# Routing a second expert layer inside the attention stage before it: scattered token rows, routing by pairs of images, places summed on TensorE, semaphores cleared in a later block

## The chip, the cores and the metric

One core of one Trainium2 chip runs the whole program, once per execution. The metric is the device time of one execution in microseconds (us). TensorE is called PE, VectorE DVE, ScalarE ACT, GpSimd POOL, and SyncE SP; DVE, ACT and POOL each take their own instructions strictly in the order written.

## The reference

The input is 16 images of 128 channels by 16 x 16 pixels. Two convolution layers come first. Then each image becomes 256 tokens of 128 channels (4096 tokens in all), and four layers are added to the tokens one after the other:

```
t = t + softmax_attention(layernorm(t))       # 8 heads of 16
t = t + experts_1(layernorm(t))               # 8 experts, hidden size 256, best 2 per token
t = t + linear_attention(layernorm(t))        # elu + 1 features, 8 heads
t = t + experts_2(layernorm(t))               # 8 experts, hidden size 512, best 2 per token
```

An expert layer computes 8 logits for each token, picks the two largest, weighs them by a softmax of the two, and sends the token through those two experts only (silu(x W) * (x V), then W2).

## The kernel before

The stages run one after the other, each a block of five instruction streams: `adaptive_conv`, `box_conv`, `softmax_attention`, a block that clears semaphores (`clear_semaphores`, L139 to L148), `experts` for the first layer (tag d, L2085), `linear_attention` (L1331), `route` (L1832) and `experts` for the second layer (tag f). A block begins when all engines have left the block ahead of it.

Both expert layers sort the (token, expert) pairs into 71 tiles of 128 rows, each tile of one expert. They do it in two ways.

**The first layer is routed by scattered rows** (class `Routing`, from L1610), inside `softmax_attention`, image by image. DVE finds the best two experts (`choose`, L1733), PE counts with two small products how many rows each expert has ahead of a token (`count`, L1750), DVE adds the counts to running bases and reads each token's slot (`places`, L1760), SP copies the image's tokens into a row buffer (`tokens_to_rows`, L1724), DVE adds the normalisation statistics (`statistics_to_rows`, L1714), and POOL writes the rows to DRAM by four indirect DMAs of 128 rows each (`scatter`, L1776, the DMA on L1789). There are two row buffers, so image n waits for the rows of image n - 2. The lists of tiles (`tables`, L1793) come at the end, and SP blanks the end of each expert's region with eight DMAs (`clear_ends`, L1686). `experts` then loads each tile with one plain DMA by SP.

**The second layer is routed afterwards**, in the block `route`, for all 4096 tokens at once: normalisation, choice, counting, a scan over tiles, one-hot products that invert the list, all in a chain between DVE, ACT and PE. `experts` then gathers each tile by an indirect DMA of POOL (L2186) and scatters its results by another (L2193).

**Linear attention** is a software pipeline over the 16 images (`pipeline`, L112). Each engine has a list of parts with lags: in step s a part with lag d works on image s - d, and the parts of one step run in the order of the list. On DVE (L1538 to L1607) the order is shifts (-2), features (0), sums (1), normalise (2), combine_first and moments (-4), statistics (4). `combine_first` (L1555) adds the results of the first expert layer to the tokens. POOL does one addition per image, tokens plus heads (L1418). PE makes the logits of the second layer with lag 6, and ACT copies them out.

`softmax_attention` is written out as one period per image: in period n POOL splits the queries and keys of image n + 2 and scatters image n - 2; DVE takes row maxima (L1158), the places of image n - 2 and the choice of image n - 1.

In `clear_semaphores` POOL alone works, and the block is opened without the argument that leaves out POOL's drain at its end, which all other blocks have:

```python
    with nc.Block() as block:
        @block.gpsimd
        def _(pool):
            nc.gpsimd.sem_clear(range(numbers[0], numbers[-1] + 1))
```

Of the kernel before, what the change touches and what calls it, by code (L numbers as in the profile page):

```python
# [28 lines left out]
P = 128  # L29
# [135 lines left out]
def adaptive_conv(nc, top, x_dram, cw_dram, cb_dram, fuse_dram, ab_dram, fb_dram, taps_dram, scal_dram,  # L165
                  router_drams, wo_T_dram, bo_dram, routing, split, w_out_dram):
# [9 lines left out]
    with ExitStack() as ctx:  # L176
# [81 lines left out]
        def _(pool):  # L258
# [14 lines left out]
            step(nc.gpsimd.memset(routing.blank[:], 0))  # L273
            nc.gpsimd.memset(routing.blank[:, C:C + 1], Routing.NOWHERE).then_inc(blank_ready, 1)
# [3 lines left out]
            routing.constants(nc.gpsimd, step)  # L278
# [427 lines left out]
def softmax_attention(nc, top, weights, routing):  # L706
# [8 lines left out]
    with ExitStack() as ctx:  # L715
# [64 lines left out]
        @block.sync  # L780
        def _(sp):
            for n in range(N):
                routing.tokens_to_rows(sp, n, tok_ready)
            nc.disable_value_cache = True
            routing.clear_ends(sp)
            nc.disable_value_cache = False

        @block.gpsimd
        def _(pool):
# [43 lines left out]
        def _(act):  # L833
# [100 lines left out]
            routing.rstds(act, N - 1)  # L934
            routing.ratios(act)

        @block.tensor
        def _(pe):
# [27 lines left out]
            def project_v(m, b):  # L966
                pe.wait_ge(xT_ready, m + 1)
                if m >= 4:
                    pe.wait_ge(routing.count_read, m - 3)
# [108 lines left out]
            def period(n, b, known):  # L1078
# [23 lines left out]
                if image_exists(known, -2):  # L1102
                    pe.wait_ge(v_ready, images_up_to(n + 2, known))
                    pe.wait_ge(xT_ready, images_up_to(n + 3, known))
                    routing.count(pe, n - 2, COUNT)
# [18 lines left out]
            routing.count(pe, N - 2, COUNT)  # L1124
# [3 lines left out]
            routing.count(pe, N - 1, COUNT)  # L1128

        @block.vector  # L1130
        def _(dve):
# [53 lines left out]
            def statistics(n):  # L1185
                dve.wait_ge(tok_ready, n + 1)
                step(token_statistics(nc, top, n))

            def choose(n):
                routing.moments(dve, step, n)  # L1190
                routing.choose(dve, step, n, top.logits[:, 2 * n:2 * n + 2, :], top.bo_router[:])

# [10 lines left out]
            def period(n, b, known):  # L1203
# [15 lines left out]
                if image_exists(known, -2):  # L1219
                    routing.places(dve, step, n - 2, COUNT)  # L1220
# [13 lines left out]
            routing.places(dve, step, N - 2, COUNT)  # L1234
            normalise(N - 1)
            add_output(N - 1)
            statistics(N - 1)
            choose(N - 1)
            routing.statistics_to_rows(dve, N - 1)
            routing.places(dve, step, N - 1, COUNT)  # L1240
# [14 lines left out]
class Tables:  # L1255


    def __init__(self, nc, k, tag):
        self.weight = k.sb(f"{tag}_weight", [P, Moe.TOP, TILES])
        self.scattered = [k.kept_sem(f"{tag}_scattered{b}") for b in range(2)]  # L1260
        self.cleared = k.kept_sem(f"{tag}_cleared")


class Moe:
# [5 lines left out]
    def __init__(self, nc, k, hidden, tag, streamed):  # L1270
        self.F = hidden
        self.tag = tag
        self.streamed = streamed
        self.w_high, self.w_low = (k.sb(f"{tag}_{s}", [P, self.E, 2 * hidden], F32R) for s in ("w_high", "w_low"))
        if streamed is None:
            self.xn_dram = nc.dram_tensor(f"{tag}_normed", [TOK, C], F32, kind="Internal").ap()
            self.weight = k.sb(f"{tag}_weight", [P, Moe.TOP, TILES])
        else:
            self.weight, self.scattered, self.cleared = streamed.weight, streamed.scattered, streamed.cleared
        self.y_dram = nc.dram_tensor(f"{tag}_results", [TOK * self.TOP, C], F32, kind="Internal").ap()  # L1280

    def allocate_lists(self, k):
# [3 lines left out]
        if self.streamed is None:  # L1286
            self.gather = k.sb(f"{tag}_gather", [P, self.SLOT_TILES], U32)
            self.scatter = k.sb(f"{tag}_scatter", [P, self.SLOT_TILES], U32)
        else:
            self.block = k.sb(f"{tag}_block", [P, self.SLOT_TILES], I32)  # L1290
            self.best = k.sb(f"{tag}_best", [P, TILES, 8])
# [40 lines left out]
def linear_attention(nc, top, wq_dram, wkv_dram, first):  # L1332
# [9 lines left out]
    with ExitStack() as ctx:  # L1342
# [22 lines left out]
        w_in, chain_pool, own_ready, ones_ready = (  # L1365
            k.sem(f"e_{s}") for s in ("w_in", "chain_pool", "own_rd", "ones_rd"))
# [18 lines left out]
        SUM = lambda b: ps[:, 4 * b + 3, 2 * AW:3 * AW]  # L1385

# [3 lines left out]
        def _(sp):  # L1390
# [10 lines left out]
            for n in range(1, N):  # L1401
                load(n)

        @block.gpsimd
        def _(pool):
# [8 lines left out]
            nc.gpsimd.memset(top.pool_scratch[:], 0.0).then_inc(own_ready, 1)  # L1414
            for n in range(N):
                pool.wait_ge(heads_ready, n + 3)
                t = T[:, 2 * n:2 * n + 2, :]
                nc.gpsimd.tensor_tensor(t, t, heads[:, n % 2], ALU.add).then_inc(tok_ready, 1)  # L1418

        @block.scalar  # L1420
        def _(act):
# [47 lines left out]
            def logits(at, first, last):  # L1469
# [3 lines left out]

            pipeline(act, [(-1, transposed), (0, parts), (-2, normed), (-3, rstds), (6, logits),
                           (5, tokens_transposed)], N, 2)

        @block.tensor
        def _(pe):
# [21 lines left out]
            def sum_tokens(at, first, last):  # L1500
                pe.wait_ge(kf_ready, at.n + 2)
                pe.wait_ge(sum_ready, at.n + 1)
                pe.wait_ge(heads_ready, at.n + 1)
                for t in range(2):
                    ins = nc.tensor.matmul(SUM(at.b), kf[:, at.b, t, :], v[:, at.b, t, :], start=(t == 0), stop=(t == 1))
                ins.then_inc(sum_ps, 1)

            def output(at, first, last):
                pe.wait_ge(sum_ready, at.n + 3)
                pe.wait_ge(heads_ready, at.n + 1)  # L1510
                for t in range(2):
# [22 lines left out]
            pipeline(pe, [(-1, transpose), (0, project), (2, output), (6, token_logits), (1, sum_tokens),  # L1534
                          (5, transpose_tokens)], N, 2, True)

        @block.vector
        def _(dve):  # L1538
# [67 lines left out]

            def statistics(at, first_item, last):  # L1607
                dve.wait_ge(tok_ready, at.n + 3)
                token_statistics(nc, top, at.n)

            pipeline(dve, [(-2, shifts), (0, features), (1, sums), (2, normalise), (-4, combine_first), (-4, moments),
                           (4, statistics)], N, 4)


class Routing:
# [8 lines left out]
    BLOCKS = Moe.E * REGION_BLOCKS + 1  # L1624

    def __init__(self, nc, top, k, moe):
        self.nc, self.top, self.moe = nc, top, moe
        tag, E = moe.tag, self.E
        sb = lambda name, shape, dt=F32: k.sb(f"{tag}_{name}", shape, dt)
        sem = lambda name: k.sem(f"{tag}_{name}")  # L1630
        self.rows_dram = nc.dram_tensor(f"{tag}_rows", [self.BLOCKS * P, self.ROW], F32, kind="Internal").ap()
        self.blank = sb("blank_rows", [P, self.ROW], U32)
        self.before, self.ones = sb("before", [P, P], BF16), sb("ones", [P, P], BF16)
        self.names = sb("names", [P, E])
        self.starts = sb("starts", [P, E])
        self.tile_numbers = sb("tile_numbers", [P, moe.SLOT_TILES])
        self.ids = sb("ids", [P, N, 2, 2], U32)
        self.logits = sb("logits", [P, 2, E])
        self.order = sb("order", [P, 2, 8], U32)
        self.chosen = sb("chosen", [P, 2, 2, E])  # L1640
        self.both = sb("both", [P, 2, E], BF16)
        self.counts = sb("counts", [P, 2, 2, E])
        self.base = sb("base", [P, 2, 2, E])
        self.place = sb("place", [P, 2, E])
        self.own = sb("own_place", [P, 2, 2, E])
# [888 lines left out]
```

## Time and profile before

| | us |
|---|---|
| median of 3 runs | 821.54 (818.32 to 822.19) |
| the profiled execution | 818.57 |
| its span in the trace | 816.8 |
| busy in the span: PE, DVE, ACT, POOL | 673.8, 530.1, 437.7, 406.2 |

PE is busy 82% of the span, but that is a mean over stages that are bound by different engines. The prediction reads the stages one by one, from views of the trace: busy time by stretches, the chain of waits that ended last, the timeline, the summary of single lines, and the list of who waited for whom. Busy time of PE is modelled, and does not mean full speed.

### The profile page before, as it was taken

The numbers are of one execution on the slowest core, as the hardware profiler recorded it, in microseconds if no ns is written. First come the engines' busy times: TensorE is split into PE (matmuls) and PEld (weight loads), VectorE is DVE, ScalarE is ACT, GpSimd is POOL, SyncE is SP. The second block draws the span as 40 slices with busy tenths as digits, with TensorE's granted clock in tenths as the row PEclk, the third lists the DMA queues.
The fourth block names the chain that finished last, engine by engine and source line by source line (L and its number), as shares of the span: only waits on it lengthen the run. The fifth ranks groups of instructions, "written<-read, shape, count | busy, mean of one in ns | idle before, by whom it ended". The sixth has DMA issues, their size and how long they took to land. (4 is left out here: it accounts for less than half of the span.)

```text
span 816.8 us, 17562 instructions
## 1 busy us (share of the span) xinstructions
PE 673.8 (82%) x4961; PEld 520.6 (64%) x4961; DVE 530.1 (65%) x1701; ACT 437.7 (54%) x1167; POOL 406.2 (50%) x471
## 2 busy tenths in 40 slices
PE   3895978998988872689999367683899999999996
PEld 1453955665666651357888256572788888888882
DVE  6745854899999985477777479968643334433334
ACT  2332434788888860355555377758454444444435
POOL 5500433378887864056666401121267676766740
PEclk9998895999999995799999779995599999999999
DMA  6101000011111122363332321005011111111208
GB/s 215 58 2 26 2 1 1 14 44 51 53 48 48 50 61 89 101 181 104 87 92 77 101 65 52 14 10 198 11 42 45 47 47 44 50 46 46 49 23 308
DMA packets 45431, 53.16 MB, mean 65 GB/s; under 512 B 9235, under 2 KB 33179, under 8 KB 45088
## 3 DMA queue, kind: packets, MB, share of 16 engines
q1 hardware_dynamic: 36480, 34.68, 14.2%
q0 software_dynamic: 8864, 17.39, 7.0%
q8 instruction: 46, 0.75, 0.4%
q14 instruction: 41, 0.34, 0.1%
HBM read 30.33 MB, written 18.43 MB: 60 GB/s over the span
## 5 line engine op out<-in xcount | busy, mean ns | idle before, releaser
L2356 DVE TENSOR_TENSOR f_h<-ps,f_silu 128x512 f32<-128x512 f32 x71 | 49.1, 692 | 121.4 <-ACT f_silu L2307 121.4
L2193 POOL DMA_INDIRECT d_results<-d_y,d_xg x71 | 71.4, 1006 | 65.1 <-DVE d_y L2362 36.6
L2307 ACT ACTIVATE f_silu<-ps 128x512 f32<-128x512 f32 x71 | 42.4, 598 | 108.9 <-PE ps L2246 108.8
L2186 POOL DMA_INDIRECT f_xg<-f_normed,f_gather x71 | 69.0, 972 | 55.5 <-POOLq L1854 32.6
L2193 POOL DMA_INDIRECT f_results<-f_y,f_scatter x71 | 72.0, 1015 | 45.9 <-issue 32.3
L1158 DVE TENSOR_REDUCE negmax<-ps 128x2 f32<-128x512 f32 x128 | 82.4, 686 | 13.7 <-PE ps L985 12.2
L881 ACT ACTIVATE X<-ps 128x512 f32<-128x512 f32 x128 | 69.7, 601 | 28.3 <-PE ps L1004 28.3
L2267 PE MATMUL ps<-f_w_out,f_hT 128*128 x568 | 75.2, 276 | 0.6 <-DVE f_y L2362 0.6
L1789 POOL DMA_INDIRECT d_rows<-d_row_buffers,d_slot x64 | 62.7, 980 | 24.2 <-issue 14.6
L2267 PEld LDWEIGHTS ps<-f_w_out,f_hT 128*128 128x128 f32 x568 | 69.0, 192 | 0.9 <-issue 0.9
L2246 PE MATMUL ps<-f_w_high,f_x_high 128*128 x142 | 51.0, 440 | 0.0
L1002 PE MATMUL ps<-qa,ka 32*128 32x256 f32 x256 | 41.5, 340 | 8.5 <-DVE qb L1164 4.8
L1418 POOL TENSOR_TENSOR T<-T,e_heads 128x256 f32<-128x256 f32 x16 | 12.0, 752 | 71.3 <-DVE e_heads L1601 71.3
L2307 ACT ACTIVATE d_silu<-ps 128x256 f32<-128x256 f32 x71 | 27.0, 380 | 35.8 <-PE ps L2249 35.0
L2267 PE MATMUL ps<-d_w_out,d_hT 128*128 x284 | 45.1, 282 | 0.1
L2356 DVE TENSOR_TENSOR d_h<-ps,d_silu 128x256 f32<-128x256 f32 x71 | 30.0, 423 | 22.6 <-ACT d_silu L2307 22.6
L2246 PE MATMUL ps<-f_w_low,f_x_high 128*128 x142 | 44.3, 393 | 0.0
L2246 PE MATMUL ps<-f_w_high,f_x_low 128*128 x142 | 44.3, 392 | 0.0
L2319 ACT ACTIVATE f_hT<-ps 128x512 f32<-128x512 f32 x71 | 42.9, 604 | 1.1 <-PE ps L2258 1.1
L2258 PE MATMUL ps<-ident,f_h 128*128 128x128 f32 x284 | 42.7, 273 | 0.1
L1002 PEld LDWEIGHTS ps<-qa,ka 32*128 32x128 f32 x256 | 25.2, 192 | 25.1 <-DVE qb L1164 9.2
L639 PE MATMUL ps<-T,ident 128*128 128x512 f32 x32 | 23.5, 896 | 18.7 <-PEq L145 14.8
(368 smaller groups left out, 1920.8 us busy)
## 6 DMA issues: line engine op xcount, KB each, us to landing
d_xg<-d_rows SPq DMA_DIRECT2D x71, 66.0 KB, 1.8
d_row_buffers<-T SPq DMA_DIRECT2D x32, 128.0 KB, 2.3
f_raw<-in_f_in SPq DMA_DIRECT2D x16, 256.0 KB, 2.9
e_yg<-d_results SPq DMA_DIRECT2D x16, 256.0 KB, 2.7
f_ys<-f_results SPq DMA_DIRECT2D x8, 512.0 KB, 6.6
X<-in_x SPq DMA_DIRECT2D x4, 512.0 KB, 5.7
d_raw<-in_d_in SPq DMA_DIRECT2D x8, 256.0 KB, 2.7
f_w_out<-in_f_out SPq DMA_DIRECT2D x1, 2048.0 KB, 8.2
```

Source lines behind the costliest of these rows:

```text
L881: nc.scalar.activation(prob[:, h].rearrange("p t q -> p (t q)"), ps[:, h % 2, :], ACT.Exp, scale=SCALE).then_inc(prob_ready, 1)
L1002: nc.tensor.matmul(o, ka[rows, b, g, keys], qa[rows, b, g, :], start=True, stop=False)
L1158: nc.vector.tensor_reduce(negmax[:, :, h // HG, col:col + 1], ps[:, 2 + h % 2, :].rearrange("p (t k) -> p t k", t=2), AX_X, ALU.max, negat ...
L1789: nc.gpsimd.indirect_dma_start(self.rows_dram, bass.IndirectOffsetOnAxis(ap=self.slot[:, b, c, t:t + 1], axis=0), self.rows[:, b, t, c, :] ...
L2186: nc.gpsimd.indirect_dma_start(xg[:, n % 4, :], None, moe.xn_dram, bass.IndirectOffsetOnAxis(ap=moe.gather[:, n:n + 1], axis=0)).then_inc( ...
L2193: nc.gpsimd.indirect_dma_start(moe.y_dram, bass.IndirectOffsetOnAxis(ap=at, axis=0), y[:, n % RING, :], None, bounds_check=TOK * moe.TOP - ...
L2246: ins = nc.tensor.matmul(o, x[:, n % 2, :], of_expert(w, n)[:, cols], start=(i == 0), stop=(i == len(passes) - 1))
L2258: ins = nc.tensor.transpose(HT(n)[:, c * P:(c + 1) * P], h[:, n % 2, c * P:(c + 1) * P], ident[:])
L2267: ins = nc.tensor.matmul(Y(n), hT[:, n % 2, c * P:(c + 1) * P], moe.w_out[:, bass.ds(e, 1), c, :].rearrange("p e c -> p (e c)"), start=(c ...
L2307: nc.scalar.activation(silu[:, n % 2, :], GATE(n), ACT.Silu).then_inc(silu_ready, 1)
L2319: nc.scalar.activation(hT[:, n % 2, :], HT(n), ACT.Copy).then_inc(hT_ready, 1)
L2356: nc.vector.tensor_tensor(h[:, n % 2, :], UP(n), silu[:, n % 2, :], ALU.mult).then_inc(h_ready, 1)
```

## The change

The block `route` and its inversion of the list are removed, and so are the gathers by POOL in `experts`. The second layer gets a `Routing` of its own, run inside `linear_attention`. In both layers choice and places now go by batches: images (0, 1) to (10, 11) in pairs, 12 to 15 singly. PE sums the places wholly in PSUM (9 products for a pair, 7 for a single image), so DVE only multiplies and reduces; there are four row buffers; SP and ACT blank four region ends each. The clearing of semaphores moves to the head of POOL's stream in the first `experts` block, and its own block goes. In linear attention DVE takes over POOL's addition, and POOL gets the scatters. ACT's and DVE's pipelines there are unrolled.

```diff
-def clear_semaphores(nc):
...
-    with nc.Block() as block:
-        @block.gpsimd
-        def _(pool):
-            nc.gpsimd.sem_clear(range(numbers[0], numbers[-1] + 1))
+    return range(numbers[0], numbers[-1] + 1)
@@ softmax_attention, POOL @@
-                if image_exists(known, -2):
+                if 3 <= n < N - 1:
+                    routing.scatter(pool, n - 3)
+                if n >= N - 2:
                     routing.scatter(pool, n - 2)
@@ softmax_attention, DVE and PE @@
-                    routing.places(dve, step, n - 2, COUNT)
+                if image_exists(known, -2) and routing.ends_batch(n - 2):
+                    routing.places(dve, step, routing.BATCH_OF[n - 2], COUNT)
@@ linear_attention, SP @@
+            sp.dma_start(routing.moe.w_out[:], w_out_dram).then_inc(routing.moe.weights_in, 16)
+                    sp.wait_ge(tok_ready, n - 11 + 3)
+                    routing.tokens_to_rows(sp, n - 11)
+            routing.clear_ends(sp, range(Moe.E // 2))
@@ linear_attention, POOL @@
+            routing.fill(nc.gpsimd, step)
             for n in range(N):
-                pool.wait_ge(heads_ready, n + 3)
-                t = T[:, 2 * n:2 * n + 2, :]
-                nc.gpsimd.tensor_tensor(t, t, heads[:, n % 2], ALU.add).then_inc(tok_ready, 1)
+                routing.scatter(pool, n)
@@ linear_attention, PE @@
-            pipeline(pe, [(-1, transpose), (0, project), (2, output), (6, token_logits), (1, sum_tokens),
-                          (5, transpose_tokens)], N, 2, True)
+            pipeline(pe, [(-1, transpose), (0, project), (2, output), (6, token_logits), (8, count),
+                          (1, sum_tokens), (5, transpose_tokens)], N, 2, True)
@@ linear_attention, DVE @@
-            pipeline(dve, [(-2, shifts), (0, features), (1, sums), (2, normalise), (-4, combine_first), (-4, moments),
-                           (4, statistics)], N, 4)
+            pipeline(dve, [(-2, shifts), (0, features), (1, sums), (8, places), (2, normalise), (-4, combine_first),
+                           (-4, moments), (3, add_tokens), (6, row_statistics), (4, statistics), (7, choose)], N, 4, True)
+            routing.tables(dve, step)
+            routing.gaps(dve, step)
+            routing.weights(dve, step)
@@ Routing @@
+    BATCHES = [(n, n + 1) for n in range(0, N - 4, 2)] + [(n,) for n in range(N - 4, N)]
+    def await_rows_free(self, eng, n):
+        if n >= 4:
+            eng.wait_ge(self.moe.scattered[n % 4], 64 * (n // 4))
+    def mark(self, dve, step, i):
...
+        step(nc.vector.tensor_tensor(self.marks[:, i % 3, 1:1 + tiles, :], self.chosen[:, 0, 0:tiles, :],
+                                     self.chosen[:, 1, 0:tiles, :], ALU.add))
...
+            nc.vector.tensor_reduce(self.marks[:, (i + 1) % 3, 0, :],
...
+    def places(self, dve, step, i, out):
...
+        dve.wait_ge(self.count_ps, i + 1)
...
+        nc.vector.tensor_tensor(self.own[:, :, 0:tiles, :], self.chosen[:, :, 0:tiles, :],
+                                places.unsqueeze(1).broadcast_to([P, 2, tiles, E]), ALU.mult).then_inc(self.count_read, 1)
+        dve.wait_ge(self.count_read, i + 1)
+        if i >= 2:
+            for n in self.BATCHES[i - 2]:
+                dve.wait_ge(self.moe.scattered[n % 4], 64 * (n // 4 + 1))
...
+            nc.vector.tensor_reduce(self.slot[:, b, 0:tiles, :].rearrange("p t c -> p c t"), self.own[:, :, 0:tiles, :],
+                                    AX_X, ALU.add).then_inc(self.slot_ready, 1)
-def route(nc, top, moe, w_out_dram):
...
@@ experts, POOL @@
+            if stale is not None:
+                nc.gpsimd.sem_clear(stale)
```

## Rows read from the trace of the kernel before

**Rows 1.** Busy time by stretch; columns: stretch, length, busy (instructions) of PE, PEld, DVE, ACT, POOL.
```profile
131.00:330.20 199.20, 158.86 (x1712) 108.07 (x1710) 167.00 (x583) 139.38 (x336) 132.89 (x152) 0.91 0.16 47
...
460.50:550.00 89.50, 58.40 (x352) 49.80 (x352) 71.00 (x288) 58.68 (x193) 13.47 (x23) 0.88 0.17 50
550.00:585.90 35.90, 20.78 (x75) 16.75 (x75) 32.48 (x76) 26.07 (x68) 3.43 (x15) 0.55 0.31 118
585.90:816.80 230.90, 222.50 (x1387) 186.19 (x1387) 87.73 (x245) 101.14 (x246) 141.06 (x142) 0.99 0.22 67
230.00:240.95 10.95, 9.79 (x110) 6.74 (x110) 10.32 (x37) 9.04 (x23) 8.86 (x11) 1.00 0.17 51
```

**Rows 2.** Chain that ended last, second expert layer: start, length, engine and line.
```profile
585.88 4.31 PE ps L639 x6
...
601.09 1.40 PE ps L2246 x6
...
603.92 1.39 PE ps L2246 x6
```

**Rows 3.** Timeline of POOL, 236 and 304 to 317: start, length, instruction [idle before].
```profile
236.22 0.18 POOL L1781 COPY d_row_buffers<-d_ids 128x4 uint32<-128x4 uint32 x1
...
236.68 1.05 POOL L1789 DMA_INDIRECT d_rows<-d_row_buffers,d_slot  x1 [0.28 <-POOL d_row_buffers L1781]
...
304.19 0.98 POOL L1789 DMA_INDIRECT d_rows<-d_row_buffers,d_slot  x1 [2.57 <-DVE d_slot L1774]
...
308.01 0.96 POOL L1789 DMA_INDIRECT d_rows<-d_row_buffers,d_slot  x1 [0.30 <-issue]
...
317.48 0.97 POOL L1789 DMA_INDIRECT d_rows<-d_row_buffers,d_slot  x1 [1.64 <-DVE d_slot L1774]
```

**Rows 4.** Timeline of DVE in linear attention, steps 2, 5 and 6.
```profile
483.08 0.13 DVE L1573 SCALAR_TENSOR_TENSOR e_shift<-e_mean_var,e_rstd 128x2 f32<-128x2 f32 x1
...
496.86 0.14 DVE L1573 SCALAR_TENSOR_TENSOR e_shift<-e_mean_var,e_rstd 128x2 f32<-128x2 f32 x1
496.92 0.42 DVE L1580 SCALAR_TENSOR_TENSOR e_q<-e_q_exp,e_q_pos 128x256 f32<-128x256 f32 x1
...
501.51 0.14 DVE L1573 SCALAR_TENSOR_TENSOR e_shift<-e_mean_var,e_rstd 128x2 f32<-128x2 f32 x1
```

**Rows 5.** Timeline of DVE at the end of softmax attention: routing of image 15.
```profile
314.15 0.24 DVE L1740 MAX8 d_best<-d_logits 128x8 f32<-128x8 f32 x2
...
314.83 0.19 DVE L1745 TENSOR_TENSOR d_chosen<-d_names,d_order 128x32 f32<-128x32 f32 x1
...
315.54 0.19 DVE L1764 COPY d_counts<-ps 128x32 f32<-128x32 f32 x1 [0.23 <-PE ps L1757]
...
316.48 0.19 DVE L1774 TENSOR_REDUCE d_slot<-d_own_place 128x4 uint32<-128x32 f32 x1
```

**Rows 6.** Single lines summed up: duration min/median/max in ns, first and last start.
```profile
L1555 DVE SCALAR_TENSOR_TENSOR T<-e_yg,d_weight,T x64: 341/347/829, 463.1 to 528.0; 128x128 f32<-128x128 f32 x64
...
L1789 POOL DMA_INDIRECT d_rows<-d_row_buffers,d_slot x64: 954/960/1214, 171.0 to 321.3; - x64
...
L2193 POOL DMA_INDIRECT d_results<-d_y,d_xg x71: 977/977/1454, 344.4 to 457.8; - x71
```

**Rows 7.** Timeline of SP's queue, end of softmax attention.
```profile
317.45 6.17 SPq L1695 DMA_DIRECT2D d_rows<-d_blank_rows  x8
```

**Rows 8.** Single lines of the block that clears semaphores, as in rows 6.
```profile
L148 POOLq EVENT_SEMAPHORE_RANGE_CLEAR  x1: 653/653/653, 324.1 to 324.1; - x1
...
L145 POOLq DRAIN  x1: 5302/5302/5302, 324.7 to 324.7; - x1
```

**Rows 9.** Who waited for whom, 153 to 285: us in total, times, longest.
```profile
POOL ka L808 <- ACT k L862: 7.6, 12, 1.0
...
PE ps L1002 <- DVE qb L1164: 3.2, 12, 0.3
...
PE ps L993 <- DVE negmax L1158: 3.0, 11, 0.3
```

More of the change, by code:

```diff
@@ L968, in project_v @@
                 if m >= 4:
-                    pe.wait_ge(routing.count_read, m - 3)
+                    pe.wait_ge(routing.count_read, sum(images[-1] <= m - 4 for images in routing.BATCHES))
                 for t in range(2):
@@ L1506, in sum_tokens, with counts_until, count @@
                 ins.then_inc(sum_ps, 1)
+            def counts_until(step):
+                return sum(images[-1] + 8 <= step for images in routing.BATCHES)
+            def count(at, first, last):
+                if routing.ends_batch(at.n):
+                    pe.wait_ge(heads_ready, 2 + min(at.n + 8 - 3, N - 1) + 1)
+                    routing.count(pe, routing.BATCH_OF[at.n], COUNT((at.n + 1) % 2))
             def output(at, first, last):
@@ new lines, in row_statistics, with choose, places @@
+            def row_statistics(at, first_item, last):
+                if at.n == 0:
+                    dve.wait_ge(filled, 1)
+                routing.statistics_to_rows(dve, at.n)
+            def choose(at, first_item, last):
+                dve.wait_ge(logit_ready, at.n + 3)
+                routing.choose(dve, step, at.n, top.logits[:, 2 * at.n:2 * at.n + 2, :])
+                if routing.ends_batch(at.n):
+                    routing.mark(dve, step, routing.BATCH_OF[at.n])
+            def places(at, first_item, last):
+                if routing.ends_batch(at.n):
+                    routing.places(dve, step, routing.BATCH_OF[at.n], COUNT((at.n + 1) % 2))
@@ L1689, in clear_ends @@
+    def clear_ends(self, eng, experts):
         rows = self.rows_dram.bitcast(U32)
-        sp.wait_ge(self.ends_ready, 1)
-        for e in range(self.E):
-            end = sp.alloc_register(f"{self.moe.tag}_end{e}")
-            sp.reg_load(end, self.ends_i[0:1, e:e + 1])
+        eng.wait_ge(self.ends_ready, 1)
+        for e in experts:
+            end = eng.alloc_register(f"{self.moe.tag}_end{e}")
+            eng.reg_load(end, self.ends_i[0:1, e:e + 1])
             at = bass.RuntimeValue.of_register_unchecked(end).with_bounds(min_val=0, max_val=self.E * self.REGION - P)
-            sp.dma_start(rows[bass.ds(at, P), :], self.blank[:]).then_inc(self.moe.cleared, 16)
@@ L1697, in moments @@
-    def moments(self, dve, step, n):
+            eng.dma_start(rows[bass.ds(at, P), :], self.constants.blank[:]).then_inc(self.moe.cleared, 16)
+    def await_rows_free(self, eng, n):
+        if n >= 4:
+            eng.wait_ge(self.moe.scattered[n % 4], 64 * (n // 4))
+    def moments(self, dve, n):
         for t in range(2):
@@ L1968, in _ @@
-        @block.tensor
-        def _(pe):
-            keep_warm(nc, top, 3, 7)
-            pe.wait_ge(consts_ready, 1)
-            pe.wait_ge(both_ready, 1)
-            m = both[:].rearrange("p t e -> p (t e)")
-            nc.tensor.matmul(PLACE, before[:], m, start=True, stop=True)
-            nc.tensor.matmul(TOTAL, ones[:], m, start=True, stop=True).then_inc(count_ps, 1)
-            pe.sem_inc(table_ps, 2)
-            def add_group(g, b, first, last):
-                pe.wait_ge(row_ready, g + 1)
-                pe.wait_ge(column_ready, g + 3)
-                for t in range(GROUP):
-                    for c in range(2):
-                        ins = nc.tensor.matmul(
-                            FOUND[:, c, :], row[:, b, c, t, :],
-                            column[:, b, t, c, :],
-                            start=first and t == 0, stop=last and t == GROUP - 1)
-                ins.then_inc(table_ps, 1)
-            group_loop(pe, add_group)
@@ L2085, in experts @@
[L2085 to L2104 removed]
+        xg = sb("xg", [P, RING, Routing.ROW])
```

667 lines of the change are left out of this document (249 added, 418 removed).

## The prediction, made before the changed kernel ran

> **What bounds the kernel now.** I read the busy time by stretches first, because the means over the span hide the stages [rows 1]. Softmax attention, its tail and the clearing take 131.0 to 330.2, linear attention 460.5 to 550.0, `route` 550.0 to 585.9, the second `experts` the rest. The chain of waits that ended last comes next: it is PE's all through the second `experts`. After 4.31 us of warm-up products one tile follows another every 2.83 us (601.09 to 603.92), 71 tiles in all, and no other engine stands in it [rows 2]. The change alters none of these products, so that stage keeps its length, and what counts is when it begins. In `route` nothing of that stage runs, and DVE is busy 32.5 of 35.9 us: a serial stretch, all on the path [rows 1]. In linear attention DVE is busy 71.0 of 89.5 us, POOL 13.5 [rows 1], and once the pipeline is full a step takes 4.65 us (496.86 to 501.51) [rows 4]. In softmax attention a period of 10.95 us holds 10.3 us of DVE, 9.8 of PE and 8.9 of POOL [rows 1]: three engines near their limit.
>
> **The change, part by part.** Times are on the clock of the old trace. The sum is made against the profiled execution, 818.57 us (span 816.8), which stands 3 us below the median of the runs, 821.54.
>
> *The clearing block goes.* POOL clears in 0.65 us from 324.1 and then drains for 5.30 us from 324.7, to 330.0 [rows 8]; the first `experts` begins at 330.2. In the new place the clearing is off the path: POOL's first scatter in that block started at 344.4 [rows 6], 14 us after its begin. Gain 6 us. SP's eight blanking DMAs took 6.17 us (317.45 to 323.6) [rows 7] and ended that stage; four on SP and four on ACT take about 3.1, and POOL's last scatter, due about 322.2 (317.48 + 3 x 1.27 + 0.96) [rows 3], is late next. Another 1 us. Together -7, bounds -8 and -6.
>
> *Batches in softmax attention.* Places took DVE 1.13 us an image (315.54 to 316.67) [rows 5]. A pair now needs two operations and a wait, about 0.5, and its mark one reduction of some 0.2 more, while a compare and a sum per pair go. DVE is relieved by about 1.0 us per image. What can be had of it is what others waited for DVE: PE 3.2 us in 12 periods before the scores and 3.0 in 11 before the transposes of the maxima [rows 9], 0.54 a period. PE gets five small products more per pair, estimated 0.1 us an image. And POOL, whose work does not change, waited only 7.6 us in 12 periods for the keys [rows 9]: its floor is 10.95 - 0.63 = 10.3. So I take 0.4 us for each of the 11 periods 3 to 13: -4, bounds -6 and 0. That scattering moves a period later costs POOL nothing before the end, where period 14 has no splits and takes two images.
>
> *`route` goes, linear attention grows.* -35.9 us [rows 1], warm-up products excepted, which stay in front of `experts`. Against it stands the end of the last scatter, found in two steps.
>
> First, when POOL can begin. DVE gains per image: the addition, about 0.4 (a 128x256 operation took 0.42 [rows 4]); but the addition on POOL had held up DVE's combine (341 ns alone, 829 at worst [rows 6], once a step), so these two cancel. Then 0.2 for the moments, 0.15 for the statistics in the row, 0.68 for the choice (314.15 to 314.83 [rows 5]); and per pair 0.65 for a mark and 0.45 for places, estimated from the short operations of [rows 5]. Step 2 began at 483.08 and step 5 at 496.86 [rows 4]; with the statistics' wait and moments in step 4 that is 496.5. Step 5 then takes 4.8, step 6 4.95, step 7 (first choice) 5.6, step 8 (mark) 6.25: step 9 begins at 518. Its places follow shifts, features and sums, and the sums wait 0.7 for PE, which does the count first and had to wait for the mark at the very end of step 8. The first slots are ready at about 520.3, and 0.8 us later (as from 316.67 to 317.48 [rows 3, 5]) the first scatter starts: 521.1.
>
> Second, how long POOL needs. Four scatters take 3 x 1.27 + 0.96 = 4.77 us, and 0.46 passes from the copy of the ids to the next scatter [rows 3]: 5.23 an image, 16 images 83.2 without the first copy. The second pair's slots come two steps after the first, 13.1 us against POOL's 10.5, the third 11 us later: POOL waits 3.3 us in all. From step 12 on the combines are over and DVE's steps fall to 4.4 and less; POOL is then the later one, and through the four row buffers DVE waits for POOL, not the other way round. The last scatter ends at 521.1 + 83.2 + 3.3 = 607.6; `tables` and the blanking, about 6 us after the slots of image 15, lie beside its last two images. With a block change of 0.5 the second `experts` begins at 608.1 instead of 585.9: **+22**. Bounds: +13, if the first slots come 5 us earlier, POOL never waits and the end costs nothing; +30, if each wait through the row buffers costs a further 1 us for half the images.
>
> What hides the rest: loading the tiles by SP, behind the warm-up products, as in the first `experts`; normalising them (71 small DVE operations), behind 2.83 us of PE per tile; the load of w_out, in a stretch where DMA was busy 17% [rows 1].
>
> Sum: -7 - 4 + 22 = +11, so 829.6 us; I say 830.
>
> **A rule to weigh.** While POOL issued indirect DMAs beside DVE's fp32 normalisation and its additions of two SBUF inputs, one took 977 ns at the median and 1454 at worst [rows 6]: a hold-up by DVE is rare there. The Trainium skill, SBUF — State Buffer, "Who interferes with whom", says that DVE and GpSimd share a port pair under an exclusive lock, which a DVE operation with two SBUF inputs takes against a GpSimd read, and a two-port one against all of GpSimd. By that rule the combine's 829 ns is plain, and the trace agrees; whether it slows the scatters in linear attention, where DVE does much such work, is the third rival.
>
> **The rivals.**
>
> *Not slower: scatters without their gap.* Place: POOL, in linear attention. Each scatter is followed by 0.30 us in which POOL waits for nothing that shows [rows 3]. Were that only the price of working beside softmax attention's splits, 48 gaps would give back 14.4 us, and the time would be 830 - 14.4 = 815.5. It decides once a scatter comes every 1.09 us. Against it: POOL has nothing but scatters at 304 to 308, and the gap is there too [rows 3].
>
> *Softmax attention falls by all that DVE loses.* If DVE alone sets its period, 1.0 us in 11 periods is 11 instead of 4: 823. For it: DVE is the busiest there [rows 1]. Against: POOL's floor.
>
> *The port lock holds up POOL.* At the worst row, 0.48 us more for each of 64 scatters is 31 us; half of them would make it 845.
>
> *The clearing is not gone from the path*, because something in the next block still waits for POOL or its drain: +6, 836. Nothing in the code waits so.
>
> **How the numbers follow.** Forecast (POOL's scatters end linear attention, the sum as it stands, mostly 823 to 841): 0.60. Scatters without gap: 0.13, of which 0.09 comes with some of softmax attention's gain and lies below 814.5, the rest within 4 us of 818.57. Softmax attention by DVE alone: 0.14, no change that can be told. Lock: 0.07. Clearing still there: 0.06. Half a per cent, 4 us, is about what a measurement of this kernel can tell from no change. Slower: 0.60 + 0.07 + 0.06 = 0.73. The same: 0.14 + 0.04 = 0.18. Faster: 0.09. The range goes from 815 (the first rival) to 841 (the long end of the scatters): beyond it lie the lock and most of the faster cases, 0.16, and the forecast's tails, 0.04.
>
> **What would show it.** Right: no stretch between the softmax stage's last instruction and the first warm-up product longer than 1 us; a softmax period of 10.4 to 10.7; DVE steps of 5.6 to 6.8 us around the first choice; POOL's first scatter some 60 us after linear attention began, then one image every 5.2 to 5.4 us, with PE and DVE mostly idle over the last 20 us; the second `experts` 11 us later than before. Wrong: scatters at 1.1 us or below; POOL waiting for slots for more than 10 us in all; DVE, not POOL, last in linear attention; tiles in the second `experts` that no longer come every 2.83 us.

## The result, and the profile after

The changed kernel takes 852.74 us (median of 4 runs, 850.45 to 854.09); the kernel before took 820.8 (818.32 to 822.19) beside it. The ratio is 1.0391, with a 95% interval of 1.0369 to 1.0413: slower by about 32 us. The prediction was 830, with a range of 815 to 841.

The profiled executions last 816.8 and 852.3 us, 35.5 apart. Cut at the same events in both traces, but for the last cut, which after the change is the end of the last scatter:

| stretch | before, us | after, us | difference | predicted |
|---|---|---|---|---|
| to image 0's addition into T, softmax attention | 153.2 | 154.7 | +1.5 | 0 |
| from there to image 15's addition (15 intervals) | 159.6 | 171.1 | **+11.5** | **-4** |
| from there to the first warm-up product | 17.6 | 10.6 | -7.0 | -7 |
| first `experts` | 130.2 | 132.5 | +2.3 | 0 |
| linear attention and `route` (after: to the end of the last scatter) | 125.4 | 149.2 | +23.8 | +22 |
| second `experts` | 230.9 | 234.2 | +3.3 | 0 |

So two of the three terms came out near their sums; softmax attention, which was to fall by 4 us, grew by 11.5. The second `experts` begin with PE's first warm-up product, which after the change starts at 615.49, 2.6 us before the last scatter ends; counted to that product, the last two rows are +21.2 and +5.9. The 1.5 us ahead of it are no part of the change: over the twelve runs below, image 0's addition comes between 151.3 and 156.4, with nearly the same work before it.

Busy time by stretch, kernel after; columns as in [rows 1]. The second and third are about linear attention's first 89.5 us and its rest, the fourth the second `experts`; the last two are an odd and an even period of softmax attention.

```profile
131.00:336.30 205.30, 165.52 (x1766) 114.44 (x1766) 165.38 (x507) 139.63 (x336) 132.13 (x152) 0.91 0.15 45
468.60:558.10 89.50, 56.57 (x327) 48.79 (x327) 73.38 (x357) 58.25 (x201) 24.47 (x35) 0.83 0.35 112
558.10:618.10 60.00, 18.02 (x104) 13.76 (x105) 27.22 (x160) 6.03 (x26) 45.90 (x56) 0.51 0.31 94
618.10:852.30 234.20, 222.98 (x1385) 186.40 (x1383) 106.16 (x316) 101.05 (x246) 69.77 (x71) 0.98 0.23 67
203.65:214.56 10.91, 9.80 (x108) 6.73 (x108) 9.14 (x29) 9.03 (x24) 8.14 (x10) 1.00 0.14 41
214.56:227.09 12.53, 9.99 (x117) 6.95 (x117) 11.51 (x33) 9.10 (x24) 9.36 (x11) 1.00 0.18 54
```

In linear attention's last 60 us PE is busy 18, DVE 27 and POOL 46 us: POOL is the late engine, as the sum had it. Its scatters, in the view of single lines (count, duration min/median/max in ns, first and last start):

```profile
L1907 POOL DMA_INDIRECT f_rows<-f_row_buffers,f_slot x64: 963/967/1372, 529.0 to 617.1; - x64
```

The first starts 60.1 us after the stage began (predicted 60.6), the last ends at 618.1. The median is 967 ns and the gap of 0.30 us behind each is still there. DVE's work holds them up little: all that lies above the median is 1.5 us in 64 scatters.

In softmax attention, though, the addition into T no longer comes every 10.95 us: odd periods take 10.9, the even ones, which end a pair and mark it, 12.5, and two of them 14.75. An even period's critical part follows, from the timelines of DVE, POOL and PE (start, length, instruction, idle before and its releaser). `ka`, `kl` and `kb` are POOL's three operations on the keys of a later image, `negmax` is DVE's row maxima, `qb` its last step on the queries.

```profile
217.30 0.50 DVE L1832 TENSOR_TENSOR d_chosen<-r_names,d_order 128x64 f32<-128x64 f32 x1
...
217.80 1.27 POOL L810 TENSOR_TENSOR kl<-k,ka 128x512 f32<-128x512 f32 x1
217.83 1.29 DVE L1839 TENSOR_TENSOR d_marks<-d_chosen 128x32 bf16<-128x32 f32 x1
219.16 0.23 DVE L1842 TENSOR_REDUCE d_marks<-d_marks 128x8 bf16<-128x40 bf16 x1
219.29 0.77 POOL L812 TENSOR_SCALAR kb<-kl,upper,one_row 128x512 fp32r<-128x512 f32 x1 [0.21 <-POOL kl L810]
219.30 1.28 DVE L1162 TENSOR_REDUCE negmax<-ps 128x2 f32<-128x512 f32 x2
...
220.73 0.38 PE L1006 MATMUL ps<-qa,ka 32*128 32x256 f32 x2 [1.33 <-DVE negmax L1162]
...
223.01 0.38 PE L1006 MATMUL ps<-qa,ka 32*128 32x256 f32 x2 [0.52 <-DVE qb L1168]
```

The addition in `mark` starts 0.03 us behind POOL's `kl` and ends with it: 1.29 us for an operation that takes 0.17 to 0.20 where it does not begin behind one of these. The maxima behind it are late, and PE waits 1.33 and 0.52 us. In the two longest periods PE's granted clock falls behind such a wait (columns as above):

```profile
170.00:174.00 4.00, 2.23 (x24) 1.68 (x23) 3.96 (x11) 2.53 (x7) 1.60 (x3) 1.00 0.00 0
174.00:178.00 4.00, 3.92 (x31) 2.90 (x31) 2.25 (x7) 1.50 (x4) 0.00 (x0) 0.50 0.00 0
```

PE was busy 2.23 of 4 us, then works at 0.50, the 1.2 GHz level, and four products of L960 take 2.06 us instead of 1.1.

### The profile page after: what moved, and what is told of

Read it like the earlier page. It is cut to its first block and busy times, and to the rows that moved or that the text cites. A ratio compares the mean times of both kernels' runs of the same rounds, so it can differ in the third digit from the quotient of the medians.

```text
span 852.3 us, 18079 instructions
## 1 busy us (share of the span) xinstructions
PE 676.9 (79%) x5007; PEld 523.6 (61%) x5007; DVE 544.2 (64%) x1848; ACT 417.6 (49%) x1132; POOL 386.7 (45%) x453
## 5 line engine op out<-in xcount | busy, mean ns | idle before, releaser
L2046 POOL DMA_INDIRECT f_results<-f_y,f_xg x71 | 69.8, 983 | 143.9 <-DVE f_y L2198 140.3
L1907 POOL DMA_INDIRECT f_rows<-f_row_buffers,f_slot x64 | 63.4, 990 | 78.2 <-DVE f_slot L1890 60.8
L1006 PEld LDWEIGHTS ps<-qa,ka 32*128 32x128 f32 x256 | 27.0, 200 | 35.3 <-issue 19.6
L356 PE MATMUL ps<-fmap,wdiag 128*64 128x256 f32 x288 | 34.8, 397 | 4.1 <-DVE wdiag L477 4.1
L2103 PEld LDWEIGHTS ps<-d_w_out,d_hT 128*128 128x128 f32 x284 | 37.1, 191 | 0.7 <-issue 0.3
```

The costliest lines, as they stand in the source:

```text
L356: last = nc.tensor.matmul(Y(pair)[2 * CM * a:2 * CM * (a + 1), :], wdiag[:, pair % 2, a, t].rearrange("p m c -> p (m c)"), window, start=( ...
L1006: nc.tensor.matmul(o, ka[rows, b, g, keys], qa[rows, b, g, :], start=True, stop=False)
L1907: nc.gpsimd.indirect_dma_start(self.rows_dram, bass.IndirectOffsetOnAxis(ap=self.slot[:, i % 2, at + t, c:c + 1], axis=0), self.rows[:, b, ...
L2046: nc.gpsimd.indirect_dma_start(moe.y_dram, bass.IndirectOffsetOnAxis(ap=at, axis=0), y[:, n % RING, :], None, bounds_check=TOK * moe.TOP - ...
L2103: ins = nc.tensor.matmul(Y(n), hT[:, n % 2, c * P:(c + 1) * P], moe.w_out[:, bass.ds(e, 1), c, :].rearrange("p e c -> p (e c)"), start=(c ...
```

## The experiments

The ratios are to the kernel before, in the same session. "Intervals" is the time from image 0's to image 15's addition into T: 159.6 us before, 171.1 after.

**First four: is it the two-operand addition?** Theory A: the addition waits for `kl` because it reads two operands from SBUF, and that lengthens the even periods. Theory B blamed choosing two images at once.

*The sum of the choices by a reduction.*

```diff
-        step(nc.vector.tensor_tensor(self.marks[:, i % 3, 1:1 + tiles, :], self.chosen[:, 0, 0:tiles, :],
-                                     self.chosen[:, 1, 0:tiles, :], ALU.add))
+            step(nc.vector.tensor_reduce(self.marks[:, i % 3, 1:1 + tiles, :],
+                                         self.chosen[:, :, 0:tiles, :].rearrange("p c t e -> p t e c"), AX_X, ALU.add))
```

> The kernel after, with the sum of the two choices in mark made by one reduction over one tile instead of an addition that reads two operands from SBUF. Theory A (in softmax attention this addition, 128x32, waits for POOL's subtraction kl, 1.28 us beside it, and that is what lengthens every second period): the sum takes 0.2 to 0.35 us instead of 1.29 wherever kl is on, every second period falls from 12.5 us to 11 or less, the two of 14.75 too, the last addition into T comes near 313 instead of 325.8, and the kernel takes 835 to 842 us instead of 852.7. Rival B (choosing two images at once is late by itself: a longer chain on DVE, five more small products on PE): periods stay at 12.5, total 851 to 854.

851.19 us, ratio 1.0373 (1.0331 to 1.0414); intervals 167.2. The reduction takes 0.22 us beside the same `kl`, as theory A said, yet an even period still takes 12.0. The wait has only moved on (timeline of DVE and POOL):

```profile
216.45 1.28 POOL L810 TENSOR_TENSOR kl<-k,ka 128x512 f32<-128x512 f32 x1
216.48 0.22 DVE L1840 TENSOR_REDUCE d_marks<-d_chosen 128x32 bf16<-128x64 f32 x1
...
217.94 0.78 POOL L812 TENSOR_SCALAR kb<-kl,upper,one_row 128x512 fp32r<-128x512 f32 x1 [0.21 <-POOL kl L810]
...
218.15 1.34 DVE L1154 TENSOR_SCALAR xn_c<-T,ln_mean,ln_rstd 128x128 f32<-128x128 f32 x2
```

The normalising of a later image, `xn_c`, 0.60 us elsewhere, now starts 0.21 us behind POOL's `kb` and takes 1.34.

*The mark behind the maxima of heads 6 and 7.*

```diff
                 if image_exists(known, -2):
                     routing.statistics_to_rows(dve, n - 2)
+                    mark(n - 2)
...
-                if routing.ends_batch(n):
-                    routing.mark(dve, step, routing.BATCH_OF[n])
```

> The kernel after, with mark kept as it is but issued by DVE later in softmax attention, behind the maxima of heads 6 and 7 and the statistics of the next period instead of at the end of the period before. Theory A (the two-operand addition waits for POOL's kl because of where it stands): behind the maxima it meets other work of POOL, so it takes 0.2 to 0.4 us, the maxima are in time, periods fall to about 11 and the total to 835 to 842 us. If the addition meets another two-operand operation of POOL there, it is long again and the total stays above 848. Rival B (batching is late by itself): 851 to 856, since the places of a pair come later still.

851.11 us, ratio 1.0401 (1.0339 to 1.0464); intervals 169.3. The addition takes 0.19 us there, but it too pushes `xn_c` behind `kb` (1.24 us), and an even period takes 12.05, two of them 13.34 with the lower clock.

*One operation more per image in the kernel before*, behind the marks: an addition of two operands, or a copy of one.

```diff
         nc.vector.tensor_tensor(self.both[:], self.chosen[:, 0], self.chosen[:, 1], ALU.add).then_inc(self.both_ready, 1)
+        nc.vector.tensor_tensor(self.extra[:], self.chosen[:, 0], self.chosen[:, 1], ALU.add)   # first kernel
+        nc.vector.tensor_copy(self.extra[:], self.chosen[:, 0])                                  # second kernel
```

> The kernel before, with one addition more per image on DVE right behind the marks, of the same size as they (128x16, two operands from SBUF), whose result nobody reads. Theory A: POOL's kl has just begun there, so the addition takes 1.1 to 1.3 us instead of 0.18, the maxima behind it are late as in the kernel after, and each of some 13 periods grows by 0.9 to 1.6 us: total 832 to 842 instead of 820.8. Rival B (operand count is of no matter): 0.18 us an image, total within 3 us of the kernel before, and the same as the next kernel.

> The kernel before, with one copy more per image on DVE in the same place, of the same size, with one operand from SBUF, whose result nobody reads. Both theories: 0.15 to 0.25 us an image beside POOL's kl, total within 3 us of the kernel before. Should the copy take 1.1 us as well, then it is not the second operand that waits, and theory A has the wrong reason.

843.81 us (1.0283, 1.0241 to 1.0325) and 844.13 us (1.0297, 1.0248 to 1.0347). The addition did what theory A said, at a total a little above its 832 to 842, but the copy did the same, so "a second operand from SBUF" was the wrong reason. A 128x16 copy per image costs 24 us (timeline of the kernel with the copy):

```profile
207.66 1.32 POOL L812 TENSOR_TENSOR kl<-k,ka 128x512 f32<-128x512 f32 x1
207.75 1.26 DVE L1750 CAST d_extra<-d_chosen 128x16 bf16<-128x16 f32 x1
```

In one period of this trace the copy came first:

```profile
196.56 0.16 DVE L1750 CAST d_extra<-d_chosen 128x16 bf16<-128x16 f32 x1
196.69 1.28 POOL L812 TENSOR_TENSOR kl<-k,ka 128x512 f32<-128x512 f32 x1
```

That period lasted 10.98 us, the other twelve of the first thirteen 12.2 to 14.45. In the kernel with the addition the same happened twice, with 0.16 us and periods of 11.02 and 10.88. So the same operation in the same place costs next to nothing where it does not begin behind `kl`.

Neither A nor B stood. Theory C: DVE's operations that can collide with POOL's `ka`, `kl` and `kb` stand in a stretch, between the addition into T and `xn_c`, where PE waits for DVE. In the kernel before they just fit: the marks begin together with `kl`, and `xn_c` begins 0.17 us ahead of `kb` (timeline of DVE and POOL, kernel before):

```profile
211.23 0.18 DVE L1748 TENSOR_TENSOR d_both<-d_chosen 128x16 bf16<-128x16 f32 x1
211.23 1.31 POOL L812 TENSOR_TENSOR kl<-k,ka 128x512 f32<-128x512 f32 x1
...
212.59 0.60 DVE L1150 TENSOR_SCALAR xn_c<-T,ln_mean,ln_rstd 128x128 f32<-128x128 f32 x2
212.76 0.91 POOL L814 TENSOR_SCALAR kb<-kl,upper,one_row 128x512 fp32r<-128x512 f32 x1 [0.21 <-POOL kl L812]
```

Whatever makes DVE later there loses a race and waits for the rest of POOL's operation. Rival D: DVE sets the period by its sum.

**Second four: place or amount?**

*The same copy, some four microseconds later*, behind the division of the heads, where POOL scatters.

```diff
                     normalise(n - 1)
+                    if known >= 2:
+                        nc.vector.tensor_copy(routing.extra[:], routing.chosen[:, 0])
```

> The kernel before, with the same extra copy as in the run with one operand, but two microseconds further on in DVE's order: behind the division of the heads, where POOL issues scatters, instead of ahead of the maxima and of the normalising of the next image. Theory C (what counts is where DVE's work lies: ahead of the normalising xn_c it meets POOL's kl and makes DVE late for PE; elsewhere it is covered): the copy takes 0.15 to 0.3 us and the total stays within 4 us of the kernel before, against +24 for the same copy ahead. Rival D (DVE sets the period, any added work lengthens it): 14 times 0.2 us at least, and if work of DVE costs a multiple of itself, as ahead of the maxima, again 15 us or more.

820.43 us, ratio 1.0005 (0.9983 to 1.0027); intervals 160.0, periods of 10.96. It is made for 14 images instead of 16, and takes 0.27 us in ten of them, 0.45 in the longest (L1217):

```profile
216.30 0.27 DVE L1217 CAST d_extra<-d_chosen 128x16 bf16<-128x16 f32 x1
```

Nearly the same work costs 24 us in one place and nothing that can be told in the other. Rival D is out.

*The changed kernel with the mark later and `xn_c` ahead of the choice.*

```diff
+                if image_exists(known, 3):
+                    normed(n + 3, 1 - b)
                 if known != 0:
                     choose(n - 1)
...
-                if image_exists(known, 2):
-                    normed(n + 2, b)
```

> The kernel after, with mark issued behind the maxima of heads 6 and 7 (as in the run with mark later) and besides the normalising of the next image issued before the choice instead of behind those maxima. Nothing is left out or added. Theory C: xn_c then runs 1.9 to 2.5 us behind the addition into T, between POOL's qa and ka, so it does not meet kb and takes 0.6 us; the choice and mark take its old place; marked periods fall from 12.05 to 11.0 to 11.3, the last addition into T comes 7 to 10 us earlier than in that run, and the total is 840 to 845. Rival D (DVE sets the period by its sum): the work is the same, so periods and total stay, 849 to 852.

840.98 us, ratio 1.0278 (1.0248 to 1.0307); intervals 160.6. Odd periods take 10.91, even ones 11.13, none shows the lower clock. `xn_c` now runs between `qa` and `ka`, and the mark just ahead of `kb` (timeline of DVE and POOL):

```profile
211.42 0.57 DVE L1154 TENSOR_SCALAR xn_c<-T,ln_mean,ln_rstd 128x128 f32<-128x128 f32 x2
...
214.12 0.21 DVE L1840 TENSOR_TENSOR d_chosen<-r_names,d_order 128x64 f32<-128x64 f32 x1
214.37 0.19 DVE L1847 TENSOR_TENSOR d_marks<-d_chosen 128x32 bf16<-128x32 f32 x1
214.40 0.81 POOL L812 TENSOR_SCALAR kb<-kl,upper,one_row 128x512 fp32r<-128x512 f32 x1 [0.21 <-POOL kl L810]
```

An order of the same instructions without the collisions gives back 11.8 of the 32 us.

*Only the clearing moved, in the kernel before.*

```diff
-            clear_semaphores(nc)
+            stale = take_used_semaphores()
```

> The kernel before, with only the clearing of semaphores moved from a block of its own into the first experts block. By the prediction's first term, 5.95 us of POOL (0.65 and a drain of 5.30) leave the path: 813.5 to 815.5 against 820. The rival that something in the next block still waits for POOL: 819 to 821.

815.21 us, ratio 0.9942 (0.9922 to 0.9963): 5.5 us less, against 5.95 worked out for the term.

*Batches of one in the second layer alone, in the kernel after.*

```diff
+        if moe.tag == "f":
+            self.BATCHES, self.BATCH_OF = [(n,) for n in range(N)], list(range(N))
```

> The kernel after, with batches of one image instead of two in the second layer alone. The prediction's term (POOL's scatters end linear attention, beginning with the first slots, which come when a pair is complete): the first scatter starts one step of DVE earlier, 60 us behind the start of the stage becomes 54 to 56, scatters stay at 1.27 us, and the second experts begin 3 to 6 us earlier: total 847 to 850. Rival (DVE or the row buffers set the end of linear attention): more operations per image on DVE, so the total is the same or up to 4 us longer.

849.28 us, ratio 1.0372 (1.0347 to 1.0397). Linear attention began at 466.3 in this trace, so the first scatter comes 52.4 us into it instead of 60.1 (54 to 56 were expected), and the last ends after 144.4 instead of 149.2:

```profile
L1909 POOL DMA_INDIRECT f_rows<-f_row_buffers,f_slot x64: 963/967/1367, 518.7 to 609.7; - x64
```

Of the 7.7 us by which POOL can begin earlier, 4.9 arrive at the end: POOL's scatters set it, with more waits for slots between them (9.1 us in all against 5.1). The total, by 3.5 us less, is at the edge of what a measurement tells.

**The rest.**

*The first layer's part alone, mended*: as in the run with `xn_c` ahead, but linear attention and `route` as before.

```diff
-        linear_attention(nc, top, d["lin_wq"], d["lin_wkv"], d["f_out"], first, second.streamed)
+        linear_attention(nc, top, d["lin_wq"], d["lin_wkv"], first)
+            route(nc, top, second, d["f_out"])
```

> The kernel with the normalising ahead and mark later, but with the second layer as in the kernel before: linear attention without routing, and a route stage. So the first layer's part of the change alone, mended, with the clearing moved. By theory C (the second layer's part costs 27 us from the start of linear attention to the end: 24 at POOL's scatters and 3 at the start of the second experts): 841 - 27 = 814, between 811 and 817, and the same as the run with only the clearing moved, since choosing two at once gives nothing where the period has its floor elsewhere. If something in the first layer, another than the periods, still costs time: above 819. If two at once is worth something once it is mended: below 811.

813.51 us, ratio 0.9935 (0.9911 to 0.996). So the second layer's part costs 841.0 - 813.5 = 27.5 us, and pairs in the first layer give nothing once mended: odd periods stay at 10.91, the intervals are 162.0 in this trace, and the total is that of the next kernel, which has no pairs.

*The clearing moved and the blanking shared, in the kernel before.*

```diff
-            routing.clear_ends(sp)
+            routing.clear_ends(sp, range(Moe.E // 2))
...
+            routing.clear_ends(act, range(Moe.E // 2, Moe.E))
```

> The kernel before, with the clearing moved and the eight blanking DMAs of the first layer shared between SP and ACT, as in the kernel after: the prediction's further 1 us. The eight took 6.2 us on SP; shared they take about 3, and POOL's last scatter, some 1 to 2 us sooner done than SP, is late next: 1 to 2 us less than with the clearing alone, so 813 to 814.5. If POOL's scatters already end that stage: no difference to it (815).

813.42 us, ratio 0.9915 (0.989 to 0.994). The load of the first tile is issued at 323.56 instead of 324.87, with image 15's addition at 312.2 in both. The totals alone do not tell the shared blanking from the clearing, as their 95% intervals overlap. This kernel is as fast as the one above, with far less changed, and beats the kernel before by 0.6 to 1.1%.

*Four warm-up products instead of three ahead of the second `experts`.*

```diff
-            keep_warm(nc, top, 3, 7)
+            keep_warm(nc, top, 3 if out is None else 4, 7)
```

> The kernel after, with four products instead of three that keep PE warm at the start of the second experts (eight records instead of six). Their results are not used. If the 2.9 us that the start of this stage takes longer come from PE's products at the lower clock behind an idle stretch: PE is then busy up to the first tile, the first tiles' products take 0.4 to 0.6 us a pair sooner, and the stage is 1 to 3 us shorter, total 850 to 852. If they come from the tiles' loading by SP: no change, or up to 1 us more.

854.08 us, ratio 1.041 (1.0364 to 1.0456): no gain. The first tiles' products still take 1.05 us a pair, against 0.63 later, and from the last scatter's end to the first result stored it is 17.3 us against 16.4. What the low clock costs at this start stays open.

*All that the runs gave the change*: `xn_c` ahead, mark later, batches of one, and another order at the start of both `experts` blocks.

```diff
-            for n in range(4):
-                normed_x(n)
             for n in range(2):
+                normed_x(n)
+            for n in range(2):
                 low_x(n)
+                normed_x(n + 2)
```

> The change with everything that the runs so far give it: normalising ahead and mark later in softmax attention, batches of one in the second layer, and at the start of both experts blocks DVE makes the first tile's low part before it normalises the tiles 2 and 3, instead of after. Nothing is left out. Theory: the three add up, as they lie in different stages: 841 - 5 (batches of one) - 1 to 1.5 (in the second experts the low part of tile 0, at 624.5 in the kernel after, can start at 623.2) = 834 to 836, with 15 us instead of 16.4 from the last scatter's end to the first result stored. Rival for the start (the tiles' loading or PE's clock sets it, not DVE's order): 16.4 us as before, total 836 to 838. In either case slower than the kernel before by about 15 us, all of it from the second layer.

833.36 us, ratio 1.0162 (1.0123 to 1.0201). In the kernel after, tile 0's low part stood behind four normalisings, each waiting for its tile (DVE; then POOL's first result):

```profile
622.08 0.35 DVE L2181 TENSOR_SCALAR f_x_normed<-f_xg 128x128 f32<-128x128 f32 x1 [7.20 <-DMA f_xg<-f_rows]
...
624.27 0.35 DVE L2181 TENSOR_SCALAR f_x_normed<-f_xg 128x128 f32<-128x128 f32 x1 [0.44 <-DMA f_xg<-f_rows]
624.53 0.28 DVE L2186 TENSOR_TENSOR f_x_low<-ps,f_x_high 128x128 fp32r<-128x128 f32 x1
...
634.49 0.99 POOL L2046 DMA_INDIRECT f_results<-f_y,f_xg  x1 [16.39 <-DVE f_y L2198]
```

In the new order:

```profile
604.11 0.35 DVE L2191 TENSOR_SCALAR f_x_normed<-f_xg 128x128 f32<-128x128 f32 x1 [7.00 <-DMA f_xg<-f_rows]
604.90 0.34 DVE L2191 TENSOR_SCALAR f_x_normed<-f_xg 128x128 f32<-128x128 f32 x1 [0.44 <-DMA f_xg<-f_rows]
605.19 0.29 DVE L2196 TENSOR_TENSOR f_x_low<-ps,f_x_high 128x128 fp32r<-128x128 f32 x1
...
615.08 0.99 POOL L2056 DMA_INDIRECT f_results<-f_y,f_xg  x1 [14.75 <-DVE f_y L2208]
```

From the first normalising to the low part 1.1 us instead of 2.45, and 14.75 us instead of 16.4 from the last scatter's end (600.33 here) to the first result. Mended throughout, the change remains 14 us slower than the kernel before: the second layer's part stays.

## Why the prediction was wrong

- **The clearing, -7: right.** The tail fell by 7.0 us; in runs of their own the clearing gave 5.5, with the blanking shared 6.0.
- **Batches in softmax attention, "-4, bounds -6 and 0": the step that failed.** It said that "DVE is relieved by about 1.0 us per image", and took as gain "what others waited for DVE", 0.54 us a period. Two things were wrong in it.

  First, the gain was not there. In the kernel with `xn_c` ahead, where these collisions are gone, two periods hold 19.04 us of DVE against 2 x 10.32 before [rows 1], a relief of 0.8 us an image. Yet its 15 intervals take 160.6 us against 159.6. Busy time of two of its periods, then its waits from 153 to 285, as in [rows 9]:

```profile
198.75:220.78 22.03, 19.77 (x225) 13.63 (x225) 19.04 (x61) 18.08 (x46) 17.43 (x21) 1.00 0.17 51
...
DVE negmax L1162 <- PE ps L989: 12.6, 22, 0.8
...
PE ps L997 <- ACT q_low L856: 3.3, 12, 0.3
PE ps L1006 <- DVE qb L1168: 3.2, 12, 0.3
```

  DVE now waits 12.6 us for PE. PE's wait before the scores is 3.2 us as before, and the one before the transposes of the maxima 3.3 us, now put down to ACT. So neither was DVE's to give back; what holds the period at 10.9 us is not shown.

  Second, the step asked how much work DVE has, not where it stands. Pairing gathers the compare, the addition and the reduction of two images in front of the maxima of one period. There they meet POOL's `kl`, or make `xn_c` late, and PE pays: the six even periods take 13.7 us more, two of them with the lower clock, the six odd ones 0.7 less and the last three intervals 1.6 less. The bound of 0 was therefore no bound. The run with the copy shows the size of the cliff: 24 us for 0.16 us of work an image.
- **The rule that was weighed was the right one, in the wrong place.** The third rival looked for DVE holding up POOL's scatters in linear attention; these kept a median of 967 ns, and the longest, 1372 ns, ran beside a DVE operation with two SBUF inputs (L1926). What happened was POOL holding up DVE in softmax attention. The trace of before had the sign: in line L1745 the compare takes 0.47 us at the median, beside POOL's `ka`, and 0.19 at the least.

```profile
L1745 DVE TENSOR_TENSOR d_chosen<-d_names,d_order x16: 191/470/596, 155.8 to 314.8; 128x32 f32<-128x32 f32 x16
```

  The Trainium skill, SBUF — State Buffer, "Who interferes with whom", says that the engine that issues first keeps the shared ports for its whole instruction; that copies and tensor-scalar operations can take them, as can additions of two SBUF inputs against a GpSimd read; and that a reduction never does. The runs agree in each: copy 1.26 us, addition 1.29, `xn_c` 1.34 behind POOL and 0.60 ahead of it, reduction 0.22.
- **Linear attention, +22: near, +23.8.** First scatter after 60.1 us (60.6), DVE's steps around the first choice 5.5 to 7.0 us (5.6 to 6.8), an image every 5.3 us (5.23), about 5 us of waiting for slots (3.3). The block change of 0.5 us behind the last scatter did not come: the next block began 2.6 us ahead of its end.
- **"What hides the rest": partly wrong.** The second `experts` took 3.3 us more, 2.9 of it ahead of the first result: 16.4 us from the last scatter's end, against 13.5 from the first warm-up product before. The warm-up products could not hide the loading, as the first tile is normalised only at 622.08, 4.0 us behind that end. The tiles' normalising is hidden once they flow, but not for the first tile, where DVE does it in order ahead of the low part; 1.6 us of it went with the order. The first `experts` took 2.3 us more. In this trace the first layer's last scatter ended 11.9 us behind image 15's addition, 1.3 us after the first warm-up product, and the first result was stored 27.5 us behind that addition; in the seven other runs with pairs in the first layer it was 9.1 to 9.4 and 24.4 to 25.0. So the 2.3 us belong to this execution, and are not laid to the change.

With the measured terms: 1.5 + 11.5 - 7.0 + 2.3 + 23.8 + 3.3 = 35.4, the difference of the spans up to rounding. (In the first rival 830 - 14.4 is 815.6, not 815.5; nothing hangs on it.)

## What to carry to other kernels

A wait that ends with one engine is a gain only if no other would end it just as late: here PE's 3.0 us for DVE became 3.3 for ACT. In a stage whose engines interlock, ask of moved work not how long it takes but which operations of the neighbouring engine it will stand beside, and how much time it has before the next engine waits: look for operations that take several times their usual time, and for pairs that begin within 0.2 us of each other. Averaging work over two iterations by batching is a gain only if the iteration that carries the batch has room for it. A serial stage of 36 us is worth removing only if the work that replaces it lengthens the stage that takes it in by less than that: here 64 scatters at 1.27 us were 81 us of POOL, and linear attention grew from 89.5 to 149.2 us.

## What the runs showed of the hardware

- A VectorE copy of 128x16 elements took 1.26 us behind a GpSimd subtraction of 1.32 us, and 0.27 us with POOL at a scatter; a reduction of 128x64 took 0.22 us beside a subtraction of 1.28.
- Which of two operations waits is decided by hundredths of a microsecond: an addition that began with `kl` took 0.18 us, one that began 0.03 us behind it 1.29; a copy that began 0.13 us ahead of it took 0.16, one that began 0.09 behind it 1.26.
- An idle stretch of TensorE as short as 1.33 us, with 0.52 us more soon after, was followed in two of six even periods by 6 to 7 us at the 1.2 GHz level; in the other four it was not.
- The block behind POOL's scatters began 2.6 us before the last of them ended (615.49 against 618.10), where no drain of POOL stood between the two; the drain in the kernel before took 5.30 us.
